# Ends of three stages in a fused feed-forward and attention kernel: adds and stores by block, and a turn moved behind eight matmuls

**Profiler page.** One profiled execution on the slowest core, in us unless ns is written; L12 is line 12 of the kernel. 1 busy time (PEld: TensorE's weight loads), 2 busy tenths in 40 slices (PEclk: granted clock), 3 DMA queues, 4 the chain that ended last, 5 costly groups with the idle time before them and its releaser, 6 DMA issues. The chain is left out here.

```text
span 2421.9 us, 53973 instructions
## 1 busy us (share of the span) xinstructions
PE 2374.0 (98%) x16104; PEld 2159.3 (89%) x16104; DVE 1873.6 (77%) x3303; ACT 1320.2 (55%) x3759; POOL 720.4 (30%) x713
## 2 busy tenths in 40 slices
PE   5999999999999999999999999999999999999999
PEld 4888787887778999999999999999999998888877
DVE  6559999999961787888888888888888876666653
ACT  3335555555543777777777777777777771111120
POOL 2006666666641122222222222222222213131100
PEclk8999999999999999999999999999999999999999
DMA  9633333333337787888888888888888879665622
GB/s 340 237 122 92 95 95 95 97 116 95 96 119 238 241 302 278 294 302 297 289 285 297 301 294 282 292 300 304 285 285 298 301 268 295 217 224 198 219 70 104
DMA packets 434116, 542.35 MB, mean 224 GB/s; under 512 B 36980, under 2 KB 350100, under 8 KB 429460
## 3 DMA queue, kind: packets, MB, share of 16 engines
q1 hardware_dynamic: 391300, 398.43, 48.2%
q0 software_dynamic: 36864, 134.23, 16.4%
q10 hardware_dynamic: 5904, 9.06, 1.1%
HBM read 440.59 MB, written 101.01 MB: 224 GB/s over the span
## 5 line engine op out<-in xcount | busy, mean ns | idle before, releaser
L1319 DVE CUSTOM_DVE_ANT_0 at_sm<-ps,at_mask 128x544 f32<-128x544 f32 x512 | 370.1, 723 | 232.0 <-PE ps L1227 225.5
L1260 PE MATMUL ps<-at_pt,at_v_raw 128*128 128x128 f32 x4096 | 540.8, 275 | 0.0
L1260 PEld LDWEIGHTS ps<-at_pt,at_v_raw 128*128 128x128 f32 x4096 | 497.6, 192 | 0.0
L1379 ACT ACTIVATE at_pt<-ps 128x512 f32<-128x512 f32 x512 | 305.9, 598 | 292.2 <-PE ps L1236 279.7
L954 POOL TENSOR_TENSOR pr_m<-pr_qn,tb 128x256 f32<-128x256 f32 x320 | 331.3, 1054 | 311.4 <-DVE pr_qn L923 296.2
L1392 ACT ACTIVATE at_pr<-at_sm,at_nm 128x544 f32<-128x544 f32 x512 | 383.7, 750 | 15.6 <-DVE at_nm L1319 11.5
L1306 DVE TENSOR_TENSOR at_k_lo<-shared,at_k_hi 128x1088 fp32r<-128x1088 f32 x256 | 325.9, 1273 | 0.0
L772 PE MATMUL ps<-pr_hi,xh 128*128 (+1 forms) x768 | 317.5, 413 | 5.9 <-DVE pr_qn L923 4.8
L1182 POOL DMA_INDIRECT at_v_raw<-v_cache,at_idx x256 | 277.8, 1085 | 113.5 <-issue 62.1
L1236 PE MATMUL ps<-constants,at_pr 128*128 128x128 f32 x2048 | 306.9, 272 | 0.1
L774 PE MATMUL ps<-pr_hi,xl 128*128 (+1 forms) x768 | 303.2, 395 | 0.0
(11 more groups left out here) (233 smaller groups left out, 4283.6 us busy)
## 6 DMA issues: line engine op xcount, KB each, us to landing
shared<-k_t SPq DMA_DIRECT2D x1024, 128.0 KB, 4.1
qk_t<-pr_stage SPq DMA_DIRECT2D x160, 256.0 KB, 2.2
shared<-qk_t SPq DMA_DIRECT2D x64, 512.0 KB, 7.9
o_t<-at_ot SPq DMA_DIRECT2D x64, 512.0 KB
shared<-ri_d SPq DMA_DIRECT2D x32, 1024.0 KB, 8.3
o_raw<-o_t SPq DMA_DIRECT2D x32, 1024.0 KB, 6.0
f_w<-wqkv SPq DMA_DIRECT2D x12, 1024.0 KB, 6.1
s_k_in<-k_cache SPq DMA_DIRECT2D x16, 512.0 KB, 7.7
```

The source lines that it names most:

```text
L1260: e.matmul(sums(w, k), v_raw[:, q, c, g * D:(g + 1) * D], pt[:, jj % 4, c * P:(c + 1) * P], start=(k == 0 and c == 0), stop=False, skip_gr ...
L1319: e.tensor_tensor_reduce(out=sm[:, r, :], in0=scores(r), in1=mask[:, q, :], scale=-SC, scalar=3e38, op0=ALU.add, op1=ALU.min, accum_out=nm ...
L1379: e.activation(pt[:, jj % 4, :], ps_w(jj % 2), ACT.Copy).then_inc(s_pt, 1)
```

**Timings so far.**

| what | value |
|---|---|
| time, three executions | 2423.72, 2424.05, 2424.26 us; median 2424.05 us |
| profiled execution | time 2424.02 us, span 2421.9 us |
| granted TensorE clock, mean | 0.995 of full speed |
| busy, share of the span | PE 98%, PEld 89%, DVE 77%, ACT 55%, POOL 30% |
| first `ffn`, start of its logits on PE | 93.30 us |
| output projection, last matmul issued | 2340.71 us |
| second `ffn`: first instruction on ACT / start of the logits on PE | 2343.92 us / 2343.94 us |
| second `ffn`: duration of the 32 logits matmuls | 3.64 us |
| last store issued (L499) | 2417.43 us |

**Task.**

```python
x = x + _L0_ffn_ref(_L0_cond_ref(x, ...), W_base, b_base, W_gate, A, B)      # scaling 1
x = x + _L1_ffn_ref(_L1_cond_ref(x, Wq, Wk, Wv, Wo, ...), W_base, ...)       # scaling 2

# the feed-forward part, both times
logits = xf @ W_router.T
topk_p, topk_i = jax.lax.top_k(jax.nn.softmax(logits, axis=-1), 2)
combine = sum(one_hot(topk_i, 8) * (topk_p / sum(topk_p)))
h = einsum('nd,erd->ner', xf, A_stack) * combine[..., None]
out = xf @ W_base.T + b_base + einsum('ner,eor->no', h, B_stack) * SCALING

# the end of the attention part
return jnp.einsum('bse,de->bsd', o, Wo)        # o: 32 heads of 128
```

**Change tried.** Three places change. In `output_projection` TensorE signals the last unit after each of its four blocks, and VectorE waits for each block of that unit by itself; all other units are signalled and awaited whole as before. In `ffn` the wait for the copied logits and their four transposes move from ahead of the passes to behind the first eight passes of the first block; both runs of `ffn` get this. In the second `ffn` alone (no `weights`) the outputs of the last 512 tokens are stored by four transfers of one block each, every one issued once VectorE has written its block, in place of one transfer of all four.

```diff
--- before.py
+++ after.py
@@ -494,16 +494,22 @@
                 load(2)
                 load(3)
             for i in range(NB):
-                e.wait_ge(s_ev, KB * (i + 1))
                 cols = slice(i * 512, (i + 1) * 512)
-                e.dma_start(out[:, cols].rearrange("(k p) n -> p k n", p=P), resid[i]).then_inc(s_out[i % BUF], 16)
+                if i == NB - 1 and not weights:
+                    for k in range(KB):
+                        e.wait_ge(s_ev, KB * i + k + 1)
+                        e.dma_start(out[k * P:(k + 1) * P, cols], resid[i][:, k, :]).then_inc(s_out[i % BUF], 16)
+                else:
+                    e.wait_ge(s_ev, KB * (i + 1))
+                    e.dma_start(out[:, cols].rearrange("(k p) n -> p k n", p=P), resid[i]).then_inc(s_out[i % BUF], 16)
                 if i + 2 < NB and not weights:
                     e.wait_ge(s_out[i % BUF], 16 * (i // BUF + 1))
                     load(i + 2)
                 if weights and i == NB - 2:
                     weights.load(e, 1, 1)
             for q in range(BUF):
-                e.wait_ge(s_out[q], 16 * NB // BUF)
+                pieces = KB - 1 if q == (NB - 1) % BUF and not weights else 0
+                e.wait_ge(s_out[q], 16 * (NB // BUF + pieces))
 
         @block.vector
         def _(e):
@@ -636,10 +642,12 @@
                                     start=(k == 0), stop=(k == KB - 1))
                     if k == KB - 1:
                         last.then_inc(s_lt, 1)
-            e.wait_ge(s_lc, 1)
-            for t in range(KB):
-                last = e.transpose(ps[:, 0, t * P:(t + 1) * P], lgt[:, t * P:(t + 1) * P], cst[:, C_ID:C_ID + P])
-            last.then_inc(s_rt, 1)
+
+            def turn_logits():
+                e.wait_ge(s_lc, 1)
+                for t in range(KB):
+                    last = e.transpose(ps[:, 0, t * P:(t + 1) * P], lgt[:, t * P:(t + 1) * P], cst[:, C_ID:C_ID + P])
+                last.then_inc(s_rt, 1)
 
             def turn_weights(i):
                 e.wait_ge(s_v, done["route", i])
@@ -675,6 +683,8 @@
                             e.wait_ge(s_wh, k + 1)
                         e.matmul(out, w_hi[:, k, rows], x_hi[:, k, cols], start=(k == 0), stop=False)
                         e.matmul(out, w_hi[:, k, rows], x_lo[:, k, cols], start=False, stop=False)
+                    if i == 0 and ob == 0:
+                        turn_logits()
                     for k in range(KB):
                         if i == 0 and ob == 0:
                             e.wait_ge(s_wl, k + 1)
@@ -1521,9 +1531,12 @@
                 if isinstance(m, int) and m == 0:
                     for x in s_ot:
                         e.wait_ge(x, 32 * B // 2 + 32)
+                end = isinstance(m, int) and m == HK * CB - 1
                 e.wait_ge(s_mm, m + 1)
                 wait(e, s_acc, m * KB)
                 for ob in range(KB):
+                    if end:
+                        e.wait_ge(s_mm, m + 1 + ob)
                     a = att[:, ob, c * 512:(c + 1) * 512]
                     if isinstance(m, int) and m < CB:
                         e.tensor_copy(a, ps[:, bank + ob, :]).then_inc(s_acc, 1)
@@ -1555,7 +1568,9 @@
                     e.wait_ge(s_olo, u + 1)
                 for r in range(REP):
                     last = e.matmul(out, w_hi[par][:, r, cols], o_lo[q][:, r, :], start=False, stop=(r == REP - 1))
-            last.then_inc(s_mm, 1)
+
+                if ob == KB - 1 or (isinstance(u, int) and u == HK * CB - 1):
+                    last.then_inc(s_mm, 1)
 
         turns(e, HK * CB, PER, 2, step)
```

**Estimate beforehand.** Apart from the two ends, where nothing overlaps, TensorE was taken as the bound, busy for 98% of the span. Gains of 1.86 + 0.95 + 0.95 + 1.8 = 5.56 us gave 2418.5 us, range 2416.7 to 2421.0 us.

**Effect.** Change in run time: -0.22%.

| | before | changed |
|---|---|---|
| time, median | 2425.13 us (19 executions, 2423.72 to 2427.24) | 2420.26 us (19 executions, 2418.66 to 2422.28) |
| ratio to before | | 0.9978, 95% interval 0.9971 to 0.9984 |
| profiled execution, time / span | 2424.02 / 2421.9 us | 2421.79 / 2419.6 us |

The changed kernel is faster by 0.22%, which is 5.3 us of 2425.13 (3.9 to 7.0 by the interval); the two medians lie 4.87 us apart. Whether it clears 0.2% is not settled, since the interval reaches to 0.16%. The execution profiled took 2421.79 us, more than the median.

What follows compares the result with a forecast made beforehand.

Steps and rivals of the forecast that it cites:

- the four terms: Gains forecast for output projection, logits turn in each ffn, and last store: 1.86 + 0.95 + 0.95 + 1.8 = 5.56 us.
- as the forecast leaned: Whole kernel: chance 0.63 of being faster by over 0.2% (4.85 us), 0.34 within 0.2%, 0.03 slower.
- The adds of the last unit: End of output projection: three of four adds finish under TensorE's blocks, one remains; second ffn starts 1.86 us earlier.
- The turn of the logits, first ffn: First ffn: same gap and slack as the second, so another 0.95 us, passed on by the long TensorE-bound stages behind.
- The turn of the logits, second ffn: Second ffn: TensorE's 1.14 us wait for ScalarE's copy goes, about 0.2 us returns waiting for routing weights; net 0.95 us.
- same slack: Both ffns: routing weights were claimed equally early before TensorE's need, so the first ffn also gains 0.95 us.
- The last store: End of second ffn: last 256 KB piece, issued at the same moment, lands in 2.2 us, not 4.0; 1.8 us sooner.
- The way to the other side: Attention: shifted phase of transfers and engines costs 25 ns in each of 256 rounds, 6.4 us, giving 2424.9 us.

**Why the prediction was right, and which of its terms were not.**

The prediction was 2418.5 us, 5.56 us under the 2424.05 us that it started from, in a range of 2416.7 to 2421.0 us. The time was 2420.26 us, and by the ratio the gain was 5.3 us (3.9 to 7.0). The main cause of the measured outcome is that the change takes 4.54 us out of four places where one engine stood and waited for another, or the end waited for a store: 1.79 us between the output projection and the second ffn, 1.13 us behind the last adds, and 0.89 and 0.73 us in the two ffns, read in a second profile of the changed kernel, the one in which the first ffn ran at full clock. They are additive: with one part alone its own stretch moves by the same amount (1.80, 1.16, and 0.91 with 0.70 us) and the others stay. About 0.8 us between 4.5 and 5.3 us is not explained; the interval holds both.

So the mechanism held, but that 5.3 us lies so near the forecast 5.56 us is partly luck: the four terms measure 1.02 us less than forecast, 0.67 us of it in the last store, 0.22 us in the second ffn, 0.07 and 0.06 us in the other two. And 4.54 us is less than the 4.85 us that make 0.2%; that the change clears 0.2%, as the forecast leaned, is shown neither by the stretches nor by the interval.

**The adds of the last unit.** Forecast: four adds of 2.48 us shrink to one, 1.86 us. Measured: 1.80 us, from 3.91 to 2.11 us. The step held. The remaining add takes 0.69 us and not a quarter of 2.48 us: four single ones would be 2.76 us, the four in a row took 2.48 us, and 2.48 less 0.69 is 1.79 us.

**The turn of the logits, first ffn.** Forecast: the wait of 1.14 us for ScalarE's copy goes and 0.2 us come back before the turn of the routing weights, net 0.95 us. Measured: 0.91 us with the turn alone and 0.89 us in the whole change, at full clock. The forecast that the long stages behind it pass this on was borne out on a larger shift: with 24 matmuls more at this place, 5.56 us, the 2230 us of projections, attention and output projection kept their length (2230.13 us, against 2229.86 us before), and the time rose by 4.8 us (2.7 to 7.3). A shift of 0.9 us is below the 1.2 us by which these stages scatter, so for it this is argued and not shown.

**The turn of the logits, second ffn.** Forecast: 1.14 us less, given back by a new wait of 0.2 us, net 0.95 us. This term was mis-sized: 0.73 us, and 0.70 us with the turn alone. From the start of the logits to the low-by-high passes of the first block, which follow the moved turn, it takes 5.88 us in the second profile of the changed kernel and took 7.13 us before, a gain of 1.25 us. Then 0.10 us went because these four passes take 1.01 us (2345.19 to 2346.20 us) where other groups of four take 0.91 us. In the kernel before the first pass behind the turn of the logits takes 0.32 us and the next ones 0.23 us; in the changed one both the first pass behind the logits (0.33 us) and the group behind the turn are slower so, one place more. And the wait for the routing weights costs 0.33 us: from the last pass group ahead of it to the turn of these weights it is 1.25 us (2350.76 to 2352.01 us) where it was 0.92 us before:

```profile
2356.51 1.08 PE L681 MATMUL ps<-f_x_hi,f_w_lo 128*128 128x512 f32 x4
2357.43 0.60 PE L649 MATMUL ps<-constants,shared 128*128 128x128 f32 x4
```

The last 0.09 us are small differences in the other passes. The routing itself came when it was forecast: its weights are ready 12.64 us behind the start of the logits (12.66 us forecast). TensorE wanted them sooner than was said: the forecast took 2357.5 us for the turn of the routing weights before the change, the row has 2357.43 us, and less 1.14 us that is 2356.3 us and not 2356.4 us. The "same slack" in the two ffns was not the same either: before the change the weights were ready 1.70 us ahead of their turn in the first ffn and 1.53 us ahead in the second, and the new wait costs 0.21 us in the first and 0.33 us in the second. The row shows only 0.18 us as idle time, since the modelled end of the matmul before lies inside the wait: the distance of two starts tells more than the idle time in brackets.

**The last store.** Forecast: a transfer of 256 KB lands in 2.2 us, as the 160 stores of the projections do, in place of 4.0 us for 1 MB, so 1.8 us. This is the term that was furthest off: 1.13 to 1.17 us. That the last piece is issued at the same moment as the whole store before held (2.75 us behind the start of the last adds, both times). But this store lands in 2.5 us even with no other under way: with only the fourth block stored, the time from the last adds to the end is 5.68 us, 1.54 us less than the 7.22 us before. With the other three transfers, issued 0.66 us apart just ahead of it, it lands in 2.9 us, and the time to the end is 6.05 to 6.09 us, another 0.4 us. So about 0.3 us of the miss came from pricing the store by another store of the same size, and 0.4 us from leaving out the three transfers ahead of it. The Trainium skill, "DMA: Bandwidth & Descriptors", section "Anatomy of one DMA — SWDGE (gpsimd) path", fits a transfer as about 2.0 us and its bytes over 436 GB/s, for transfers that GpSimd issues. By it 256 KB would take 2.6 us and 1 MB 4.4 us (estimates); this case's traces, for SyncE's queue, have 2.5 us alone and 4.0 us.

**The way to the other side.** As the strongest case against a gain the prediction named a shift of phase between attention's transfers and engines, 6.4 us in its 256 rounds. It did not come: over eight profiles the long middle lies between 2229.4 and 2230.6 us, with and without the change.

**What is chance in a single pair of profiles.** The spans of the first profiles before and after the change differ by only 2.3 us where the change gives 4.5 us. Of the missing 2.2 us, 1.54 us are the logits of the first ffn, which ran at half clock in that profile of the changed kernel, and 0.69 us the long middle (2230.55 against 2229.86 us). In other pairs the start of the first ffn alone, between 91.7 and 94.3 us, would move the difference by up to 2.6 us. Whole executions scatter with the clock too: of 27 executions of the kernel before, the ten with a mean granted clock of 0.994 took 2427.1 us on average and the fourteen with 0.995 took 2425.0 us. Where in them the clock was lower is not on record, so whether this has a part in the unexplained 0.8 us stays open.

**What to carry to other kernels.**

Where two stages meet, count what still stands behind the last matmul or the last add: work signalled by group there can be signalled by piece, and the gain is the group less one piece (1.8 us of 2.5 here). When a step is moved behind other work, look for who needs its result: its lateness came back as 0.33 us more of waiting, two steps on. Splitting the last store paid less than the times of the sizes said (1.13 us in place of 1.8), more than half of the difference because the last piece landed 0.4 us later behind the others; and gains of a microsecond are read from stretches between two instructions, as whole executions of one kernel scatter here by 3.5 to 7.8 us.

**What was not expected of the hardware.**

In all eight profiles the granted clock of TensorE was low in parts of the first 60 us: its mean from 20 to 30 us was 0.50 to 0.57, and there TensorE first stood until 25 us for a transfer, 8.2 to 10.4 us long. Behind 60 us it stood at 1.00 in seven of them for as long as TensorE had work. In the eighth it fell to half once more, at the logits of the first ffn. Columns: stretch in us, its length, busy us of PE, PEld, DVE, ACT and POOL with counts, granted clock, DMA share, GB/s; the changed kernel's first profile:

```profile
88.00:91.00 3.00, 3.00 (x24) 2.89 (x21) 1.16 (x2) 1.08 (x2) 0.00 (x0) 1.00 0.59 203
91.00:93.30 2.30, 0.17 (x6) 0.06 (x5) 0.59 (x1) 0.06 (x1) 0.00 (x0) 0.94 0.42 149
93.30:95.00 1.70, 1.70 (x12) 0.44 (x16) 1.09 (x2) 1.70 (x4) 0.00 (x0) 0.50 0.51 33
95.00:97.00 2.00, 2.00 (x20) 0.55 (x15) 2.00 (x5) 2.00 (x5) 0.00 (x0) 0.64 0.94 361
97.00:99.00 2.00, 2.00 (x19) 0.78 (x12) 1.81 (x4) 0.92 (x2) 0.00 (x0) 1.00 1.05 410
```

TensorE had been busy up to 91.1 us, then idle for 2.13 us until the next block began, and came back at 0.50, the 1.2 GHz level, before 2.4 GHz were granted again. The 32 logits matmuls took 5.18 us in place of 3.64 us. The Trainium skill, "TensorE: Matmul & The Clock Gate", section "What's actually happening", says that a gate passes the clock of 2.4 GHz whole or halved by how busy the engine has lately been; the fall behind an idle stretch agrees. But the length of the idle time alone does not decide it here: at the same place in the profile with 24 matmuls more TensorE was idle for 2.54 us, and at the start of the second ffn of the kernel before for 2.84 us, and both kept 1.00:

```profile
92.96 3.64 PE L635 MATMUL ps<-shared,f_g 128*32 128x512 f32 x32 [2.54 <-PEq L186]
...
2343.94 3.64 PE L635 MATMUL ps<-att,f_g 128*32 128x512 f32 x32 [2.84 <-PEq L1603]
```

What decides it was not tried.

The idle time itself varies with a store. The `nc.Block` ahead of the first ffn ends with a wait for its last store to `k_t`; DMA issues of the kernel before, of the changed one, and of the one with 24 matmuls more:

```profile
k_t<-s_k_out SPq DMA_DIRECT2D x1, 512.0 KB, 2.8
```

```profile
k_t<-s_k_out SPq DMA_DIRECT2D x1, 512.0 KB, 3.2
```

```profile
k_t<-s_k_out SPq DMA_DIRECT2D x1, 512.0 KB, 3.6
```

With 2.8, 3.2 and 3.6 us to landing TensorE is idle for 1.72, 2.13 and 2.54 us: 0.4 us more for each 0.4 us of the store. Why the same store takes up to 0.8 us longer was not tried.
